# Issuing the expert loads of batches 1 to 3 from ScalarE's queue instead of SyncE's

**Profiler page.** The page is one execution under the profiler, slowest core; times in us unless marked ns, Lnnn a source line. Parts: engine busy times, 40 slices in busy tenths (PEclk is TensorE's granted clock), DMA queues, the critical chain, the costliest instruction groups (busy, mean ns, idle before and its releaser), DMA issues.

```text
span 424.1 us, 11477 instructions
## 1 busy us (share of the span) xinstructions
PE 366.8 (86%) x3889; PEld 273.3 (64%) x3890; DVE 261.6 (62%) x726; ACT 168.5 (40%) x258; POOL 228.5 (54%) x172
## 2 busy tenths in 40 slices
PE   3897899899898754799979399999999999999980
PEld 3475467767765553465745268888888888888860
DVE  6358348557736873663775147777777777777740
ACT  3424344636442120314112215555555555555520
POOL 3102610917842733271446716777777777777751
PEclk9998999999989967899989869999999999999996
DMA  6819251394565612177357514433333333333322
GB/s 224 274 24 321 106 203 49 69 307 166 161 172 189 226 54 77 45 259 114 75 147 233 147 55 75 77 75 75 75 75 75 75 75 75 75 75 75 51 25 25
DMA packets 34050, 50.62 MB, mean 119 GB/s; under 512 B 3390, under 2 KB 20700, under 8 KB 34012
## 3 DMA queue, kind: packets, MB, share of 16 engines
q1 hardware_dynamic: 25384, 36.17, 29.6%
q0 software_dynamic: 8176, 13.65, 14.5%
q10 hardware_dynamic: 452, 0.28, 0.2%
HBM read 31.92 MB, written 18.16 MB: 118 GB/s over the span
## 4 chain that ended last, share of the span: by engine, by line
PE 67%; DVE 10%; DMA 9%; issue 5%; POOL 3%; ACT 3%; POOLq 1%; ACTq 1%; DVEq 0%; SPq 0%
PE ps L1668 14%; PE ps L1375 11%; PE ps L1649 6%; PE ps L1648 6%; PE ps L1652 6%; PE ps L1394 3%; PE ps L1464 3%; PE ps L1660 3%; DMA out_dram<-wg_s,qd 3%; DVE sm L999 3%; POOL routed L581 3%; PE ps L1489 3%; PE ps L1639 2%; DMA routed<-h,idx 2%; PE ps L1557 2%
## 5 line engine op out<-in xcount | busy, mean ns | idle before, releaser
L612 POOL TENSOR_TENSOR w_lo<-we,w_hi 128x1024 fp32r<-128x1024 f32 x30 | 74.0, 2466 | 27.1 <-ACT w_hi L789 27.1
L1668 PE MATMUL ps<-we,qeo 128*128 x312 | 76.5, 389 | 1.5 <-ACT qeo L774 1.1
L1668 PEld LDWEIGHTS ps<-we,qeo 128*128 128x128 f32 x312 | 58.1, 192 | 20.3 <-issue 12.8
L774 ACT COPY qeo<-ps 128x512 f32<-128x512 f32 x39 | 22.9, 587 | 117.2 <-PE ps L1660 117.2
L622 POOL DMA_INDIRECT out_dram<-wg_s,qd x30 | 46.8, 1559 | 35.3 <-DMA out_dram<-wg_s,qd 14.2
L1278 DVE TENSOR_TENSOR w_halves<-we,w_halves 128x1024 fp32r<-128x1024 f32 x30 | 36.8, 1225 | 7.1 <-ACT w_halves L789 7.0
L1250 DVE CAST rT_halves<-ps 128x256 fp32r<-128x256 f32 x30 | 12.7, 425 | 42.3 <-PE ps L1557 42.3
L581 POOL DMA_INDIRECT routed<-h,idx x32 | 32.7, 1023 | 10.3 <-issue 9.0
L1639 PE MATMUL ps<-we,xn 128*128 x72 | 36.7, 635 | 0.0
L789 ACT CAST w_halves<-we 128x1024 fp32r x30 | 31.5, 1049 | 0.4 <-issue 0.4
L789 ACT CAST w_hi<-we 128x1024 fp32r x30 | 31.6, 1053 | 0.0
(11 more groups left out here) (224 smaller groups left out, 714.2 us busy)
## 6 DMA issues: line engine op xcount, KB each, us to landing
rowbuf<-routed SPq DMA_DIRECT2D x39, 260.5 KB, 2.9
we<-in_ffn_w_kernel_dram SPq DMA_DIRECT2D x16, 512.0 KB, 5.8
we<-in_ffn_wo_kernel_dram SPq DMA_DIRECT2D x8, 512.0 KB, 7.7
routed<-z SPq DMA_DIRECT2D x9, 260.5 KB, 2.6
xs<-in_attn_x_dram SPq DMA_DIRECT2D x4, 512.0 KB, 12.1
out_dram<-xs SPq DMA_DIRECT2D x4, 512.0 KB, 4.3
h<-gb_dram SPq DMA_DIRECT2D x16, 128.0 KB, 5.7
we<-in_wmod_dram SPq DMA_DIRECT2D x1, 1024.0 KB, 10.2
```

The costliest lines, as they stand in the source:

```text
L612: g.tensor_tensor(w_lo[1], expert_up(e, 1), w_hi[1].bitcast(F32), ALU.subtract)\
L1668: last = mm(down_ps, eit[s % 2][:, k, :], weights(e, 2 * FT * F + k * D, D), start=k == 0, stop=k == KF - 1)
```

**Timings so far.**

| | us |
|---|---|
| median of 3 runs | 430.7 |
| lowest, highest | 423.73, 430.96 |
| profiled execution, device time | 425.93 |
| its span in the trace | 424.1 |
| TensorE busy | 366.8 (86%) |
| VectorE busy | 261.6 (62%) |
| GpSimd busy | 228.5 (54%) |
| ScalarE busy | 168.5 (40%) |
| mean granted TensorE clock | 0.952 of full |

**Computes.**

```python
mod = (_silu(L0_c) @ L0_wmod).reshape(4, 6, 1, -1)
sa, ca, ga, sb, cb, gb = (mod[:, i] for i in range(6))   # ga, gb: magnitude kept at 0.25 or more
h = _layernorm(x) * (1 + ca) + sa
# retention: q, k, v projections; scores = (q k^T) * gamma^(n-m), causal; ret = scores v
# group norm over each head and the whole sequence; gate = silu(h wg + bg)
x = x + ga * ((gate * ro) @ wo + bo)
h = _layernorm(x) * (1 + cb) + sb
top_w, top_i = top_k(h @ gate_kernel, 2);  combine = softmax(top_w) on one_hot(top_i)
h0 = einsum('bsd,edm->bsem', h, w0);  h1 = einsum('bsd,edm->bsem', h, w1)
x = x + gb * einsum('bse,bsem,emd->bsd', combine, silu(h0) * h1, wo)
```

**Modification.** The function that issues the three transfers of an expert takes the engine as an argument. Experts 0 and 1 are still issued by SyncE. Experts 2 to 7 are issued by ScalarE: the even one after it has moved the first half of the queries of the batch, the odd one after it has moved the first half of the keys. All transfers count up the same semaphore as before, and the wait for `gb_out` ahead of expert 6 goes with it.

```diff
+        def load_expert(eng, e):
+            for o, w, k, n in we_v:
+                eng.dma_start(we[:, e, o:o + k * n].rearrange("p (k n) -> p k n", k=k),
+                              w[e].rearrange("(k p) n -> p k n", p=P)).then_inc(we_in, 16)
...
@@ SyncE
             for b in range(B):
                 p = b - 1
                 sp.wait_ge(front.full, front.filled(b, "q0"))
-                if b == B - 1:
-                    sp.wait_ge(gb_out, 16)
-                load_expert(2 * b)
+                if b == 0:
+                    load_expert(sp, 0)
                 sp.wait_ge(front.full, front.filled(b, "k0"))
-                load_expert(2 * b + 1)
+                if b == 0:
+                    load_expert(sp, 1)
                 if p >= 0:
                     store_x(p, x2_out)
...
@@ ScalarE
                 queries(b, 0)
+                if b == B - 1:
+                    act.wait_ge(gb_out, 16)
+                if p >= 0:
+                    load_expert(act, 2 * b)
                 if p >= 1:
                     top_tanh(p - 1)
                 queries(b, 1)
...
                 keys(b, 0)
+                if p >= 0:
+                    load_expert(act, 2 * b + 1)
                 keys(b, 1)
```

More of the change, by code:

```diff
@@ L374, in load_x @@
                 sp.dma_start(xs[:, b * NC:(b + 1) * NC, :], x_v[b]).then_inc(x_in[b], 16)
[L376 to L379, removed]
             sp.dma_start(c_s, c).then_inc(c_in, 16)
```

**Outcome.** Faster: a run takes 1.1% less time than it did.

| | before | after |
|---|---|---|
| median of 20 runs each, us | 430.56 | 429.87 |
| lowest, highest, us | 423.73, 455.99 | 421.22, 436.70 |
| profiled execution, device time, us | 425.93 | 423.37 |
| its span, us | 424.1 | 421.5 |
| ScalarE busy, us | 168.5 | 168.5 |

The compared runs give a ratio of 0.989 (95% interval 0.985 to 0.993): about 1% faster, within 2%. The medians of all 20 runs differ by less, 0.2%, because the comparison leaves out the runs over 1.5% above the fastest of their kernel, and both kernels spread over more than that.

The account below looks back on a forecast made before the run. It took the front part's chain to run mostly through TensorE, with VectorE between two passes. A loss of 0.1 to 0.3 us and gain of about 0 accompanied a forecast of 429.5 us, range 424 to 433.5.

Parts of the forecast that it names:

- a loss of 0.1 to 0.3 us: Passes 1 to 3: the part of 9 to 10 us of added ScalarE queue time said to reach the chain.
- 9 to 10 us of issues fall into waits of ScalarE for TensorE: Passes 1 to 3: eighteen moved load issues fit ScalarE's idle times, only 0.1 to 0.3 us reaching the chain.
- at most 2.2 was put down: ScalarE's queue: three issues of one expert take 1.4 to 1.5 us, at most 2.2 us.
- issues that take longer: Strongest way to slower: longer issues on ScalarE or a full queue; 1.5 us exposed per six groups, 9 us, about 440 us.
- The 0.1 us that pass 1 was to lose: Pass 1: issues run from 51.04 to 52.43 us, delaying second queries that came at 52.33 by about 0.1 us.
- nothing on the chain waits for an expert, gain about 0: SyncE's side: earlier loads gain about 0; no chain step awaits an expert, and stores and row loads were not held up.
- the 1 us that was put down: Passes 2 and 3: loads start 1 us earlier, no longer behind a wait for the modulated rows.

**Why the prediction was right.**

The prediction was a time within 2%, 429.5 us in a range of 424 to 433.5; the measured median is 429.87 us against 430.56, and the compared runs stand at 0.989 (0.985 to 0.993). Its sum was a loss of 0.1 to 0.3 us. Added to the 430.7 us of the three runs it knew, that gives about 430.9 us; nothing in it says why it named 429.5, so that this figure came within 0.4 us of the measured median is luck. What was right with its reason is "about no change".

**Main cause: ScalarE had the room, so moving eighteen issues to it cost nothing that the traces show.** The prediction said that 9 to 10 us of issues fall into waits of ScalarE for TensorE. They took 10.4 us in six places (1.4 to 2.6 us each; at most 2.2 was put down), and ScalarE's idle times before the next projection were 1.3 to 4.6 us and still ended with TensorE. When eighteen small transfers were added behind each expert load, 65.4 us of issues in all, the kernel became 41.3 us slower (474.5 us against 433.25): the issues do block ScalarE once its wait is used up, and at least 24 us more than the change's own still cost nothing. In passes 2 and 3 the third issue of the even expert took 1.22 and 1.57 us instead of 0.5; issues that take longer were what the prediction feared most, and here the waits of 3.5 and 4.6 us behind them covered them.

**The 0.1 us that pass 1 was to lose wasn't lost.** The step was that the issues begin when the activations of the queries end, at 51.04 us. They begin with the first of them: 48.63 us against 48.62. The distance from first to second queries was 3.33 us after and 3.32 us before. In the Trainium skill, "DMA: Bandwidth & Descriptors", the section "Issuing engines are not separate DMA queues" says that issuing from several engines saves only the sequencer's time to initiate the transfers; the trace agrees, with the DMA engines moving the same 50.62 MB, at a mean of 119 and 120 GB/s.

**On the other side, "nothing on the chain waits for an expert, gain about 0" missed a second way in which a load acts: it can hold up TensorE's own instructions.** In passes 2 and 3 the even expert had stood behind a wait for the modulated rows, and the change starts it up to 2.9 us earlier (expert 6, the even one of pass 3: 117.12 in place of 120.02 us), not the 1 us that was put down. The prediction looked only at who waits for the data. TensorE stood still for 1.36 us between two fixed matmuls at 127.56 us, and with the expert early the stop was gone. That is 1.4 us, 0.3% of the time.

What TensorE waited for there stands in the traces. They keep transfers of kind "instruction": on one queue (q8) packets of 16384 bytes, one every few microseconds in the front part. In the eight traces TensorE stops 47 times for more than 0.15 us inside a run of small matmuls before 170 us, and each time it goes on 1.26 to 1.62 us after such a packet has ended. From one of these stops to the next in the same trace lie 256 TensorE instructions (matmuls, weight loads and those of its sequencer) or a whole multiple of that (256 from the stop near 120 us to that near 128 us in the kernel before). So it waits for its program. The Trainium skill, "Runtime: NRT & Kernel Launch", section "Instruction fetch mechanics", says that each engine fetches its program in blocks of 16 KiB, 256 instructions, over its own DMA queue, and that crossing a boundary is mostly hidden; packet size and distance agree, and here the cost was not hidden.

The table has the order of events in pass 3, in us. The boundary is the place behind the 89th of the 128 matmuls; where TensorE did not stop, its time is the start of the run plus the 1.10 us that the first 89 took.

| kernel | first issue of expert 6 | instruction packet | TensorE at the boundary | stood still |
|---|---|---|---|---|
| before | 120.02 | 126.45 to 127.52 | 127.56 | 1.36 |
| changed | 117.12 | 123.62 to 124.74 | 127.85 | 0 |
| changed, run again | 121.43 | 127.90 to 128.97 | 132.14 | 0 |
| all on SyncE, issued early | 117.72 | 124.67 to 125.63 | 128.26 | 0 |
| ScalarE, issued late | 128.70 | 135.53 to 136.60 | 136.79 | 1.12 |
| only expert 6 on ScalarE | 126.33 | 133.06 to 134.17 | 136.87 | 0 |
| eighteen issues added | 152.99 | 161.47 to 162.53 | 161.80 | 2.18 |
| first two experts last | 122.64 | 130.70 to 131.83 | 135.46 | 0 |

Where TensorE did not stop, the packet had ended 2.6 to 3.6 us before. In all eight the packet starts just as the last data packets of expert 6 (1 KB and more) go out, at most 0.3 us ahead of the last one. So the instruction packet comes when the expert's burst is over, and what counts is when the burst ends, not which queue issued it: early in five, late where the load began late, and late where it began early but the added transfers drew it out to 161.5 us. That the one stands behind the other in the DMA engines is the reading that fits; no run changed the order alone. An early load can also hit another block: with the first two experts moved to the end, TensorE stopped for 2.21 us at the boundary before this one, as much as both stops of pass 3 in the kernel before (0.85 and 1.36 us). The gain of 1.4 us is therefore that of one trace pair, not a sure one.

**What stays open is the rest of the 1%.** Measured once more, against other runs of the kernel before, the changed kernel stood at 0.998 (0.993 to 1.004), so a gain of 1% is not established. The profiled pair differs by 2.6 us, in steps both ways: 0.4 us of lead was there before the first moved load, 1.0 us was lost in passes 1 and 2, 1.6 us came with the stop of 1.36 us, 0.9 us with a shorter wait for rows near 243 us, and 0.9 us with a higher granted clock in 248 to 252 us (1.00 against 0.69); smaller steps make up the difference. The spread of the executions is larger than all of this and starts ahead of the change: the first queries of pass 1 began between 48.6 and 54.9 us in the traces, and the spans mostly went with them (48.62: 421.5; 48.82: 422.0; 49.01: 424.1; 51.06: 426.1; 54.04: 436.2; 54.24: 431.3; 54.85: 431.0; with the eighteen issues added 54.45: 471.3). In the four that began after 54 us TensorE had stood still for 1.0 to 3.5 us near 40 us, and its granted clock was 0.50, the lower of its two levels (1.2 GHz), all the way from 42 to 54 us; in the three that began at 49 us it was back at 0.87 to 0.93 in 42 to 44 us and at 1.00 from 44 us on. Moving the first two experts away from that place shortened the stop to 1.0 us but not the time with the low clock; pass 1 still began at 54.04 us, and the median stood at 0.999 (0.994 to 1.004) of before. So their packets alone are not the cause of the spread.

**What to carry to other kernels.**

An engine with waits can take over the issuing of transfers: compare the issue time of each group with the idle time ahead of the next instruction of that engine, and count the issues as starting beside the last instruction, not behind it. When a load is moved, note its new start as well as its new queue, and look at what else moves in that stretch; an early load can help though nobody waits for its data, because the engines' own instructions come over the same DMA engines. Where an engine stands still with nothing to wait for, look for the instruction packets in the trace. Where executions spread by 1 to 3%, find in the trace where they part, before a difference of 1% is put down to the change.

**What the runs showed of the hardware.**

- ScalarE's queue issued transfers while its activations ran: 0.92 us of issues began 0.01 us behind the start of an activation of 0.69 us.
- A small transfer from memory to memory (256 bytes) took 0.6 us to issue from ScalarE in a row of eighteen (11.21 us), longer than most of the 512 KB loads (0.37 to 0.56 us, but 1.22 and 1.57 us for the third of a group in two places).
- TensorE stops of 0.16 to 3.61 us that the profile ascribes to "issue" came 256 of its instructions, or a whole multiple, apart and ended 1.26 to 1.62 us after a 16384-byte packet of kind "instruction" had ended (47 stops in eight traces, up to 170 us). The one near 40 us was 0 (three traces), 0.20, 1.00, 3.00, 3.03 and 3.54 us long.
- Such a packet came at the end of a 1.5 MB burst on the same DMA engines in all eight traces (124.67 us where it began at 117.72 us, 126.45 us where it began at 120.02 us).
